# Graph attention with routed experts: the weighted sum's products split in two groups and placed between the value, query and key products

**Trace summary.** How to read it: one execution, slowest core, us unless ns; L and a number is a source line. 1 busy time by engine, 2 the same in 40 slices (tenths; PEclk the granted TensorE clock), 3 DMA queues, 4 the chain that set the end, 5 groups by cost and what they waited for, 6 DMA issues and landing times.

```text
span 646.5 us, 21041 instructions
## 1 busy us (share of the span) xinstructions
PE 571.5 (88%) x4692; PEld 490.7 (76%) x4693; DVE 499.0 (77%) x1854; ACT 448.6 (69%) x1922; POOL 409.9 (63%) x587
## 2 busy tenths in 40 slices
PE   3999899999999999999999779999989999999400
PEld 2788788887887887888888658889878898898300
DVE  3799999998998998999999767666656666666284
ACT  1799799998998998988998835556555565565200
POOL 4222878877687777777876676777656566657400
PEclk9999999999999999999999989999999999999755
DMA  6995000100010000000001312233433332222299
GB/s 160 291 328 161 25 25 24 33 28 26 19 33 23 21 25 27 25 26 25 25 25 49 71 42 72 83 102 108 111 100 91 91 87 78 79 70 70 78 387 321
DMA packets 55817, 56.02 MB, mean 87 GB/s; under 512 B 8608, under 2 KB 45224, under 8 KB 55745
## 3 DMA queue, kind: packets, MB, share of 16 engines
q1 hardware_dynamic: 47040, 38.34, 20.8%
q0 software_dynamic: 8704, 16.93, 7.9%
HBM read 33.00 MB, written 23.28 MB: 87 GB/s over the span
## 4 chain that ended last, share of the span: by engine, by line
PE 76%; DMA 7%; issue 6%; DVE 4%; ACT 3%; SPq 2%; POOL 1%; POOLq 0%; ACTq 0%; DVEq 0%
PE bank L1058 16%; PE bank L1210 8%; PE bank L1066 8%; PE bank L1079 5%; PE bank L1197 5%; PE bank L1199 4%; PE bank L1202 4%; PE bank L1051 4%; PE bank L1221 4%; DMA w_sb<-expert_rows 4%; PE bank L1148 3%; PE bank L1169 2%; PE bank L1008 2%; PE bank L1114 2%; PE bank L1158 2%
## 5 line engine op out<-in xcount | busy, mean ns | idle before, releaser
L898 ACT ACTIVATE probs<-bank,neg_max 128x128 f32<-128x128 f32 x512 | 182.5, 376 | 13.6 <-DVE neg_max L686 12.3
L471 POOL DMA_INDIRECT expert_rows<-probs,tile_in x144 | 139.9, 972 | 72.8 <-issue 54.3
L434 POOL DMA_INDIRECT slots<-rows,slot x128 | 133.9, 1046 | 38.5 <-issue 37.5
L1058 PE MATMUL bank<-k_parity,q_pairs 128*128 128x256 f32 x512 | 134.6, 386 | 0.0
L826 DVE TENSOR_TENSOR q_pairs<-q_pairs,bank 128x256 f32<-128x256 f32 x144 | 60.6, 421 | 77.5 <-ACT q_pairs L965 76.9
L965 ACT ACTIVATE q_pairs<-bank 128x256 f32<-128x256 f32 x144 | 55.4, 385 | 86.0 <-PE bank L1202 84.9
L898 ACT ACTIVATION_READ_ACCUMULATOR probs<-bank,neg_max 128x1 f32 x512 | 109.4, 214 | 0.0
L1210 PEld LDWEIGHTS bank<-w_sb,probsT 128*128 128x128 f32 x576 | 86.7, 191 | 12.3 <-issue 0.2
L444 POOL TENSOR_TENSOR rstd<-var_eps,neg_half 128x2 f32<-128x2 f32 x71 | 51.1, 720 | 69.7 <-DVE var_eps L808 69.2
L1058 PEld LDWEIGHTS bank<-k_parity,q_pairs 128*128 128x128 f32 x512 | 88.5, 193 | 7.4 <-issue 0.4
L686 DVE TENSOR_REDUCE neg_max<-bank 128x4 f32<-128x512 f32 x128 | 87.4, 683 | 1.5 <-PE bank L1058 1.4
(11 more groups left out here) (147 smaller groups left out, 1226.8 us busy)
## 6 DMA issues: line engine op xcount, KB each, us to landing
tile_in<-slots SPq DMA_DIRECT2D x144, 65.0 KB, 1.8
w_sb<-expert_rows SPq DMA_DIRECT2D x16, 512.0 KB, 8.1
w_sb<-in_L_ffn_w SPq DMA_DIRECT2D x2, 2048.0 KB, 19.1
out<-x_all SPq DMA_DIRECT2D x16, 256.0 KB, 6.5
expert_rows<-probs,tile_in POOLq DMA_INDIRECT x144, 2.3
slots<-rows,slot POOLq DMA_INDIRECT x128, 2.4
slots<-fill SPq DMA_DIRECT2D x17, 65.0 KB
adj_all<-in_adj SPq DMA_DIRECT2D x1, 768.0 KB, 8.6
```

The costliest lines, as they stand in the source:

```text
L434: g_.indirect_dma_start(out=xs, out_offset=bass.IndirectOffsetOnAxis(ap=slot[:, at, u, c:c + 1], axis=0), in_=rows[:, ring, c, :], in_offs ...
L471: g_.indirect_dma_start(out=ys, out_offset=bass.IndirectOffsetOnAxis(ap=tile_in[:, u, D + 1:D + 2].bitcast(I32), axis=0), in_=tile_out[:, ...
L898: ex = a.activation(probs[:, k % 2, head, :], score_bank[2 * (k % 2) + h][:, i * P:(i + 1) * P], ACT.Exp, bias=neg_max[:, k % 2, head:head ...
L1058: last = mm(at[:, 2 * j * P:2 * (j + 1) * P], q_pairs[:, k % 2, 2 * h + j, :], k_parity[:, k % 2, :, :].rearrange("p a n -> p (a n)"), sta ...
```

**Old kernel.**

- median time: 648.94 us
- the profiled execution's own time: 648.24 us
- its span: 646.5 us
- TensorE matmul busy: 88% of the span, 4692 instructions
- TensorE weight load busy: 76%
- VectorE, ScalarE, GpSimd busy: 77%, 69%, 63%
- share of TensorE in the chain that ended last: 76%
- line 1079 (the weighted sum) in that chain: 5%
- line 1169 (the transpose behind it) in that chain: 2%

**Task.**

```python
q, k, v = (split_heads(xn @ W + b) for W, b in ((Wq, bq), (Wk, bk), (Wv, bv)))
scores = einsum('bhqd,bhkd->bhqk', q, k) / sqrt(16)
scores = where(adj[:, None] > 0, scores, NEG)
attn = softmax(scores, axis=-1)
out = einsum('bhqk,bhkd->bhqd', attn, v)      # the weighted sum
x = x + out.transpose(0, 2, 1, 3).reshape(b, n, 128) @ Wo + bo
# then: layer norm, softmax gate, top 2 of 16 experts, silu(x@w1)*(x@w2) @ w3, weighted by the gate
```

**Modification.** The function `weigh_values` now takes r, 0 or 1, and issues only the four calls (eight instructions) of that r. Those of r = 0 stand between the value and the query product of graph t+2, those of r = 1 between the query and the key product. The waits of the group move with r = 0. In the last steps, where no graph t+2 is left, both groups are issued one behind the other as before.

```diff
-                def weigh_values():
+                def weigh_values(r):
                     g = t - 1
-                    pe.wait_ge(s["pt0_done"], g + 1)
-                    pe.wait_ge(s["pt1_done"], g + 1)
-                    for r in range(2):
-                        for j in range(4):
-                            pair = v_pair[:, (k + 3) % 4, j, :, :].rearrange("p x d -> p (x d)")
-                            last = mm(out_bank[32 * j:32 * j + 32, 0:P], pair[:, r * HD:(r + 2) * HD],
-                                      probsT[:, 2 * j + r, :], start=(r == 0), stop=(r == 1))
-                    last.then_inc(s["pv_psum"], 1)
+                    if r == 0:
+                        wait(pe, s["x2_done"], t - 1)
+                        if static(t):
+                            pe.wait_ge(s["v_done"], t)
+                        pe.wait_ge(s["pt0_done"], g + 1)
+                        pe.wait_ge(s["pt1_done"], g + 1)
+                    for j in range(4):
+                        pair = v_pair[:, (k + 3) % 4, j, :, :].rearrange("p x d -> p (x d)")
+                        last = mm(out_bank[32 * j:32 * j + 32, 0:P], pair[:, r * HD:(r + 2) * HD],
+                                  probsT[:, 2 * j + r, :], start=(r == 0), stop=(r == 1))
+                    if r == 1:
+                        last.then_inc(s["pv_psum"], 1)
...
                     mm(xv_bank[:, P:2 * P], xnT[:, b, :], wv_sb[:, :], start=True, stop=True).then_inc(s["v_psum"], 1)
+                    if live(t - 1):
+                        weigh_values(0)
                     wait(pe, s["qk_done"], g)
...
                     mm(qk_bank[:, 0:P], wq_sb[:, :], xnT[:, b, :], start=True, stop=True)
+                    if live(t - 1):
+                        weigh_values(1)
                     mm(qk_bank[:, P:2 * P], wk_sb[:, :], xnT[:, b, :], start=True, stop=True).then_inc(s["qk_psum"], 1)
                 if live(t - 1):
-                    wait(pe, s["x2_done"], t - 1)
-                    if static(t):
-                        pe.wait_ge(s["v_done"], t)
-                    weigh_values()
+                    if not live(t + QKV):
+                        weigh_values(0)
+                        weigh_values(1)
                     pe.wait_ge(s["recip_spread"], t)
```

**Outcome.** Slower: a run takes 3.2% more time than it did.

The changed kernel takes 670.32 us (median of 4 runs, 668.88 to 674.58) against 649.23 us for the kernel before in runs beside it: ratio 1.0317, 95% interval 1.028 to 1.0354. That is 21.1 us slower.

The account below looks back on a forecast made before the run. The prediction took TensorE to bound the attention part; a second tile-shape round trip, 0.14 to at most 0.34 us (0.08 + 0.20 + 0.06) over about 60 steps, adds 8 to 20 us: 661 us, range 650 to 670 us.

Parts of the forecast that it names:

- TensorE sets the time of nearly every step, so the cost counts in full: Attention part: TensorE's products follow one another through the 5.20 us step, so added work counts in nearly all 64 steps.
- The waits that move ahead are met early: Before the first query product: probabilities' second copy ends at 252.58 us, the product starts at 253.65 us, so no delay.
- The idle 0.20 us ahead of the transpose is the drain of narrow tiles, not a wait: Full weight load behind the sixteen narrow instructions: its 0.20 us idle was taken for narrow tiles draining before it.
- A second round trip costs between 0.14 and 0.34 us: Each step's added passage from full to narrow weight tiles and back: 0.14 to 0.34 us, over about 60 steps.
- The lower bound: Added round trip: only 0.14 us a step if the idle time is a backlog growing with the number of narrow products.
- The upper bound: Added round trip: at most 0.08 going in, 0.20 idle and 0.06 for the full product behind, 0.34 us a step.
- The rival: an instruction queue run dry, 641 us: Narrow run: wide products between the halves let TensorE's queue fill, taking back about 0.12 us a step; chance of faster 0.15.

**Why the prediction had the right direction and mechanism, and a size too small.**

The main cause: the weighted sum's products use 128x32 weight tiles and all their neighbours 128x128 tiles, and TensorE loses time at each passage from one shape to the other. The change makes two round trips (full to narrow and back to full) of one in nearly every step, and the second costs 0.38 to 0.39 us: the stretch around the products grew from 1.58 to 1.97 us, a step from 5.20 to 5.58 us, the whole from 649.2 to 670.3 us. With sixteen products in one run at the new place the kernel took 652.3 us; in four runs of four it took 720.7 us, an ordinary step 1.29 us longer than before, 0.43 us for each of three further round trips; with full-width tiles, which compute another sum, the split order took 708.0 us and the unsplit one 709.9 us.

- **TensorE sets the time of nearly every step, so the cost counts in full.** Right in the main. 61 steps have the second round trip; 61 x 0.38 us would be 23 us, and the attention part grew by 20.9 us, so about 55 steps' worth arrived. The rest fell in steps in which TensorE waited for another engine anyway: the step that begins at 67.6 us took 7.70 us before and 7.73 us after, with 2.21 and 1.86 us of waiting for VectorE's tile `o_T` ahead of the output projection.
- **The waits that move ahead are met early.** Right. The weighted-sum products waited for another engine once in the whole attention part, 0.4 us, before and after.
- **The idle 0.20 us ahead of the transpose is the drain of narrow tiles, not a wait.** That it belongs to the change of shape and isn't a wait is right, and shown: it moved to whatever full load stands behind a narrow run (the query, the key, the transpose, the mask product) and is absent behind full-width tiles. That it is a drain was argued and not shown, since the traces don't show the inside of the engine. The Trainium skill, page "TensorEngine Tiling (Array Packing)", section "Key Properties", says that a change of the tiling mode, as against a change of tile, drains TensorE. The traces agree in the times of the starts: the next load starts 0.20 us after the last product's start at a change of shape in either direction, and along with the last product's start where the shape stays.
- **A second round trip costs between 0.14 and 0.34 us.** This is the step that missed; 0.38 us was measured. The prediction added 0.08 us for going in, at most 0.20 us of idle time and 0.06 us for the full product behind. The lower bound supposed that the idle time is a backlog that shrinks with a shorter run; it is 0.20 us behind runs of 4, 8 and 16. The upper bound took over what the transpose, one instruction, loses behind a narrow run; the query and the key product have two and lose 0.10 and 0.11 us. By the times between starts, the full products behind the narrow ones lost 0.16 us more in all than before (0.10 + 0.11 us, and the transpose got back its 0.05 us), going in cost 0.09 us more (two entries in place of one), and the narrow products with their idle time took 0.72 in place of 0.58 us, which makes 0.39 us. The point of 661 us stood for 0.2 us a step, and the time came out at 670.3 us, a shade over the upper end of the range, 670 us. That this end lay so near is in part luck: it multiplied a price that was too low, 0.34 us, by 60 steps, where about 55 counted.
- **The rival: an instruction queue run dry, 641 us.** Wrong. Wide products between the halves took nothing back; the idle time was there after 8 narrow products, and after 4, at the same 0.20 us.

What stays open: in the two profiled executions the part behind the last weighted sum is 3.2 us longer after the change (282.5 against 279.3 us), though its code is the same. The granted clock of its first 17.8 us was 0.62 after and 0.90 before. It was 0.62 as well in the kernel with all sixteen products in one run and in that with four runs of four, where the part took 279.7 and 280.5 us, so the clock alone doesn't explain it; no run was made on that. It also stays open what TensorE does in the idle 0.20 us.

**What to carry to other kernels.**

Count the changes of weight-tile shape on TensorE, not only its products: two runs of eight narrow products a step cost 21.1 us over one run of sixteen. Where the order is free, have a single-instruction product follow the run (it lost 0.05 us here, one of two instructions 0.10 us). In the profile such a passage stands as an idle weight load put down to "issue", here 0.20 us in every step whatever waits stand there, and as a longer spacing of the product ahead; where a full-width tile had no such gap at the same place, it was the shape. Before you fill a gap by interleaving, look whether the products have one shape: with full-width tiles throughout, the interleaved order cost nothing (708.0 against 709.9 us).

**What was not expected of the hardware.**

- The cost is on both sides, and the idle time was the same behind runs of 4, 8 and 16: from the last full product's start to the first narrow one 0.20 us (ordinary spacing of full f32 instructions 0.11 us), from the last narrow product's start to the first full load 0.20 us (spacing inside the run of sixteen about 0.025 us), and the first full instruction behind takes longer to the next start (0.16 us for a single one, 0.22 us between the two of a pair, in place of 0.11 us).
- Short runs save little: to the full load behind it, a run of four takes 0.34 us, of eight 0.36 us, of sixteen 0.57 us. Half the products gave back 0.21 us of 0.57, and half again 0.02 us.
- The sixteen narrow instructions with their round trip are still cheaper than sixteen full ones without: 0.57 us from the first start to the start of the full load behind them, against 1.68 us (256.27 to 257.95 us), and a step of 5.20 against 6.27 us.
